# First expert mixture: tokens gathered per block from a one-hot slot table, and results scattered in token order inside the loop

**Trace summary.** One profiled execution on the slowest core, in us unless ns is written; L12 is line 12 of the kernel. 1 busy time (PEld: TensorE's weight loads), 2 busy tenths in 40 slices (PEclk: granted clock), 3 DMA queues, 4 the chain that ended last, 5 costly groups with the idle time before them and its releaser, 6 DMA issues. The chain is left out here.

```text
span 1656.5 us, 29128 instructions
## 1 busy us (share of the span) xinstructions
PE 1235.1 (75%) x10025; PEld 906.0 (55%) x10026; DVE 846.0 (51%) x1978; ACT 609.6 (37%) x1286; POOL 325.4 (20%) x316
## 2 busy tenths in 40 slices
PE   6699999760099999965894436676655579999997
PEld 6466666560055556533563324455455457778886
DVE  3546666560011111126997979999967641122222
ACT  0123333330022222212333438888846541123332
POOL 0101111004770000016740000000000027014443
PEclk9759999755599999986986555555555569999999
DMA  3420000037231111111110110000000066111110
GB/s 89 157 62 1 0 0 0 2 81 171 50 73 41 45 34 42 34 38 35 43 30 26 62 46 25 22 22 19 9 1 0 1 178 165 30 39 50 52 41 1
DMA packets 83338, 75.26 MB, mean 45 GB/s; under 512 B 23474, under 2 KB 75550, under 8 KB 82558
## 3 DMA queue, kind: packets, MB, share of 16 engines
q1 hardware_dynamic: 54148, 53.72, 11.3%
q0 software_dynamic: 21120, 14.30, 3.7%
q10 hardware_dynamic: 8000, 6.32, 1.4%
HBM read 41.93 MB, written 26.50 MB: 41 GB/s over the span
## 5 line engine op out<-in xcount | busy, mean ns | idle before, releaser
L859 DVE TENSOR_TENSOR m_hid<-m_p_a,m_silu 128x448 f32<-128x448 f32 x64 | 40.0, 624 | 311.8 <-ACT m_silu L846 311.8
L774 POOL DMA_INDIRECT expert_in<-m_xn_all,m_to_row x64 | 83.6, 1306 | 114.1 <-issue 114.1
L806 PE MATMUL m_p_y<-m_down,m_hid 128*112 128x192 f32 x512 | 87.3, 329 | 7.1 <-DVE m_hid L859 7.1
L933 POOL DMA_INDIRECT q_got<-expert_out,from_row x64 | 83.5, 1305 | 24.8 <-issue 13.6
L806 PEld LDWEIGHTS m_p_y<-m_down,m_hid 128*112 128x112 f32 x512 | 82.3, 177 | 10.9 <-DVE m_hid L859 10.9
L1947 ACT ACTIVATE r_hid<-rb_p_h,r_own 128x128 f32<-128x128 f32 x192 | 53.0, 375 | 90.0 <-PE rb_p_h L1922 90.0
L1339 PE MATMUL q_p_r<-q_y_qk,q_minus_b 128*128 128x512 bf16 x64 | 34.8, 543 | 67.1 <-ACT q_y_qk L1307 67.1
L846 ACT ACTIVATE m_silu<-m_p_g 128x448 f32<-128x448 f32 x64 | 34.8, 543 | 130.3 <-PE m_p_g L820 130.3
L798 PE MATMUL m_p_x<-ident,m_xin 112*128 112x112 f32 x128 | 16.5, 274 | 80.4 <-DMA m_xin<-expert_in 80.4
L1626 PE MATMUL q_p_s<-q_i_qk 128*128 128x1 bf16 x64 | 12.2, 191 | 78.6 <-DVE q_i_qk L1221 58.2
L1929 PE MATMUL rb_p_y<-r_down,r_hid 128*128 x384 | 70.7, 334 | 0.0
(11 more groups left out here) (381 smaller groups left out, 3117.4 us busy)
## 6 DMA issues: line engine op xcount, KB each, us to landing
m_xin<-expert_in SPq DMA_DIRECT2D x16, 336.0 KB, 3.3
expert_out<-m_y ACTq DMA_DIRECT2D x16, 336.0 KB, 2.8
r_down<-in_down SPq DMA_DIRECT2D x9, 576.0 KB
expert_in<-a_zero SPq DMA_DIRECT2D x5, 1024.0 KB
q_y_qk<-q_i_qk SPq DMA_DIRECT2D x32, 144.0 KB, 2.0
q_i_qk<-q_y_qk SPq DMA_DIRECT2D x32, 144.0 KB, 2.0
m_up<-in_up SPq DMA_DIRECT2D x16, 256.0 KB, 8.9
r_up<-in_up SPq DMA_DIRECT2D x18, 192.0 KB
```

What stands on the lines that cost most here:

```text
L774: pool.indirect_dma_start(out=g.xg[:, :], out_offset=bass.IndirectOffsetOnAxis(ap=to_row[:, k, s:s + 1], axis=0), in_=g.xn_all[:, s, :], i ...
L806: last = nc.tensor.matmul(p_y[0:TILE, t // 2, t % 2 * D:t % 2 * D + D], hid[:, (j - 1) % 2, f, t * TILE:t * TILE + TILE], down[:, (j - 1) ...
L859: nc.vector.tensor_tensor(hid[:, j % 2, f], p_a[:, f % 2, 0:SLOT], silu[:, f % 2], ALU.mult)\
L933: pool.indirect_dma_start(out=got[:, c, k, :], out_offset=None, in_=g.yg[:, :], in_offset=bass.IndirectOffsetOnAxis(ap=g.from_row[:, c, s: ...
```

**Old kernel.**

| what | value |
|---|---|
| time, median of 3 runs | 1664.99 us (1657.74 to 1665.05) |
| the profiled execution's own time / its span | 1658.38 us / 1656.5 us |
| PE busy | 1235.1 us (75%) |
| DVE busy | 846.0 us (51%) |
| ACT busy | 609.6 us (37%) |
| POOL busy | 325.4 us (20%) |
| clock granted to TensorE, mean | 0.77 |

**Reference program.**

```python
B, L, D, E, H, N, capacity = 32, 93, 192, 8, 512, 2976, 446
scores, idx = jax.lax.top_k(xf @ Wg, 2)              # xf: (2976, 192)
weights = jax.nn.softmax(scores, axis=-1)
for k in range(2):                                   # first and second choice apart
    ik = idx[:, k]
    pos = cumsum(one_hot(ik, E), axis=0) - 1         # rank of a token at its expert
    posk = take(pos, ik)
    keep = posk < capacity
    buf = full((E, capacity), N).at[ik, posk].set(arange(N), mode='drop')
    xg = xpad[buf]                                   # rows of tokens per expert
    h = einsum('ecd,edh->ech', xg, W1)
    act = h[..., :H] * silu(h[..., H:])
    ye = einsum('ech,ehd->ecd', act, W2)
    out = out.at[buf].add(where(keep, weights[:, k], 0)[buf] * ye, mode='drop')
h = h + out
```

**Change tried.** In the order of the program:

- The stage ahead zeroes two result buffers in token order (2 x 2976 rows) in place of the slot buffer (7168 rows).
- While the logits are computed, SyncE stores the normalised rows in token order to device memory, four sequences at a time.
- VectorE builds one-hot matrices from each token's slot (row in a tile of 112, and tile), and 32 bf16 products on TensorE accumulate a table of 112 x 64 that holds the token of each slot; VectorE turns it into indices. For the first choice this is done in the routing block, for the second at the start of the loop's block, ahead of the loop on TensorE and VectorE.
- In the loop GpSimd gathers the rows of each block by four indirect DMAs of 112 rows, and scatters the results of the block three before it by four more, in token order. The 64 scatters, the block loads of SyncE and the stores of ScalarE are gone.
- The results of the first choice are loaded by SyncE in eight plain DMAs and added to the residual by VectorE in blocks 12 to 15 of the loop; those of the second are loaded by one plain DMA for each group of the quantised attention. The 64 gathers there are gone, and VectorE adds once for each sequence instead of twice.

```diff
--- before.py
+++ after.py
...
-                flat = g.xg.rearrange("a c -> (a c)")
-                per = 128 * 2048
-                for k in range(0, g.SLOTS * D, per):
-                    n = min(per, g.SLOTS * D - k) // 128
-                    sp.dma_start(flat[k:k + 128 * n].rearrange("(p m) -> p m", p=128), zero[:, 0:n]).then_inc(s_fill, 16)
+                per, total, fills = 128 * 2048, B * L * D, 1
+                for k in range(0, total, per):
+                    n = min(per, total - k) // 128
+                    for yt in g.yt:
+                        fills += 1
+                        sp.dma_start(yt.rearrange("a c -> (a c)")[k:k + 128 * n].rearrange("(p m) -> p m", p=128), zero[:, 0:n])\
+                            .then_inc(s_fill, 16)
                 sp.wait_ge(s_blank, 2)
                 sp.dma_start(g.xs.rearrange("(c p) d -> p c d", p=128),
                              blank[:].unsqueeze(1).broadcast_to([128, 32, D + 2])).then_inc(s_fill, 16)
-                sp.wait_ge(s_fill, 16 * (g.XG0 + 1))
+                sp.wait_ge(s_fill, 16 * fills)
...
+                if not keep_transposed:
+                    for s in range(0, B, 4):
+                        sp.wait_ge(s_copy, s + 4)
+                        sp.dma_start(g.xd[s * L:s * L + 4 * L, :].rearrange("(s l) d -> l s d", l=L), g.xn_all[:, s:s + 4])\
+                            .then_inc(g.s_xd, 16)
...
+        one_i, one_a = sb("one_i", [L, B, TILE], BF16), sb("one_a", [L, B, 2 * E * NTL], BF16)
+        same, i_b, a_b = sb("same", [L, B, E * NTL], BF16), sb("i_b", [L, 2, B], BF16), sb("a_b", [L, 2, B], BF16)
...
+        def one_hots(v, link, k):
+
+            tt = nc.vector.tensor_tensor
+            for c in range(0, B, 8):
+                n = slice(c, c + 8)
+                spread = lambda t, size: t.unsqueeze(2).broadcast_to([L, 8, size])
+                along = lambda t, size: t.unsqueeze(1).broadcast_to([L, 8, size])
+                tt(one_i[:, n], spread(i_b[:, k, n], TILE), along(count_b[:, 0:TILE], TILE), ALU.is_equal)
+                link(tt(same[:, n], spread(a_b[:, k, n], E * NTL), along(count_b[:, TILE:TILE + E * NTL], E * NTL), ALU.is_equal))
+                nc.vector.tensor_scalar(one_a[:, n, 0:E * NTL], same[:, n], row_of[:, 0:1], None, ALU.mult)
+                tt(one_a[:, n, E * NTL:], same[:, n], spread(count_b[:, TILE + E * NTL + c:TILE + E * NTL + c + 8], E * NTL),
+                   ALU.mult).then_inc(s_hots, 1)
+
+        def token_table(te, k, table):
+
+            for s in range(B):
+                if s % 8 == 0:
+                    te.wait_ge(s_hots, 4 * k + s // 8 + 1)
+                last = nc.tensor.matmul(table, one_i[:, s], one_a[:, s], start=s == 0, stop=s == B - 1)
+            last.then_inc(s_tab, 1)
+
+        def token_indices(v, link, k, table):
+
+            v.wait_ge(s_tab, k + 1)
+            link(nc.vector.tensor_copy(empty[:], table[:, 0:E * NTL]))
+            link(nc.vector.scalar_tensor_tensor(out=found[:], in0=table[:, E * NTL:], scalar=float(L), in1=empty[:],
+                                                op0=ALU.mult, op1=ALU.add))
+            link(nc.vector.tensor_scalar(empty[:], found[:], 0.0, 1e6, ALU.is_equal, ALU.mult))
+            nc.vector.tensor_scalar(take[:, k], found[:], 1.0, 0.0, ALU.subtract, ALU.max)
+            nc.vector.scalar_tensor_tensor(out=put[:, k], in0=empty[:], scalar=-1.0, in1=found[:], op0=ALU.add, op1=ALU.add)\
+                .then_inc(s_idx[k], 1)
...
+                    token_table(te, 0, p_tab[:, 0:2 * E * NTL])
...
-                    for k in range(2):
-                        link(nc.vector.tensor_scalar(row[:, k], row[:, k], float((16 + E * k) * SLOT - 1), None, ALU.add))
+                    link(nc.vector.tensor_scalar(row[:], row[:], float(16 * SLOT - 1), None, ALU.add))
+                    link(nc.vector.tensor_scalar(tile_of[:], row[:], 1.0 / TILE, 0.5 / TILE - 0.5, ALU.mult, ALU.add))
+                    link(nc.vector.tensor_scalar(tile_of[:], tile_of[:], MAGIC, MAGIC, ALU.add, ALU.subtract))
+                    nc.vector.scalar_tensor_tensor(out=i_b[:], in0=tile_of[:], scalar=float(-TILE), in1=row[:],
+                                                   op0=ALU.mult, op1=ALU.add)
+                    link(nc.vector.scalar_tensor_tensor(out=a_b[:], in0=tile_of[:], scalar=1.0, in1=keep[:],
+                                                        op0=ALU.add, op1=ALU.mult))
+                    one_hots(v, link, 0)
                     link(nc.vector.tensor_tensor(w[:], w[:], keep[:], ALU.mult))
-                    link(nc.vector.tensor_scalar(tmp2[:], keep[:], -1e6, 1e6, ALU.mult, ALU.add))
-                    nc.vector.tensor_tensor(to_row[:], tmp2[:], row[:], ALU.add).then_inc(s_rows, 1)
-                    nc.vector.tensor_tensor(from_row[:], row[:], keep[:], ALU.mult).then_inc(s_rows, 1)
+                    token_indices(v, link, 0, p_tab[:, 0:2 * E * NTL])
...
+            table = p_y[0:TILE, 1, 0:2 * E * NTL]
...
-                    pool.wait_ge(s_rows, 2)
-
-
-                    for k in range(2):
-                        for s in range(B):
-                            pool.indirect_dma_start(
-                                out=g.xg[:, :], out_offset=bass.IndirectOffsetOnAxis(ap=to_row[:, k, s:s + 1], axis=0),
-                                in_=g.xn_all[:, s, :], in_offset=None, bounds_check=2 * E * SLOT - 1,
-                                oob_is_err=False).then_inc(s_sc[k], 16)
-                    for k in range(2):
-                        pool.wait_ge(s_sc[k], 16 * B)
+                    pool.wait_ge(g.s_xd, 16 * B // 4)
+                    for n in range(2 * E + 3):
+                        if n < 2 * E:
+                            pool.wait_ge(s_idx[n // E], 1)
+                            wait(pool, s_xt, n - 1)
+                            for t in range(NTL):
+                                tile = n % E * NTL + t
+                                pool.indirect_dma_start(
+                                    out=xin[:, n % 2, t], out_offset=None, in_=g.xd[:, :],
+                                    in_offset=bass.IndirectOffsetOnAxis(ap=take[:, n // E, tile:tile + 1], axis=0),
+                                    bounds_check=B * L - 1, oob_is_err=False).then_inc(s_xin[n % 2], 16)
+                        if n >= 3:
+                            m = n - 3
+                            pool.wait_ge(s_y, m + 1)
+                            for t in range(NTL):
+                                tile = m % E * NTL + t
+                                pool.indirect_dma_start(
+                                    out=g.yt[m // E][:, :],
+                                    out_offset=bass.IndirectOffsetOnAxis(ap=put[:, m // E, tile:tile + 1], axis=0),
+                                    in_=y[:, m % 2, t], in_offset=None, bounds_check=B * L - 1, oob_is_err=False)\
+                                    .then_inc(s_yd[m % 2], 16)
+                    for q in range(2):
+                        pool.wait_ge(s_yd[q], E * NTL * 16)
 
                 @block.sync
                 def _(sp):
-                    for n in range(2 * E):
-                        sp.wait_ge(s_sc[n // E], 16 * B)
-                        wait(sp, s_xt, n - 1)
-                        sp.dma_start(xin[:, n % 2], xg[n]).then_inc(s_xin[n % 2], 16)
+                    sp.wait_ge(g.s_xd, 16 * B // 4)
+                    for q in range(2):
+                        sp.wait_ge(s_yd[q], E // 2 * NTL * 16)
+                    for s in range(0, B, 4):
+                        sp.dma_start(g.xn_all[:, s:s + 4], g.yt[0][s * L:s * L + 4 * L, :].rearrange("(s l) d -> l s d", l=L))\
+                            .then_inc(s_back, 16)
+                    sp.wait_ge(s_back, 16 * B // 4)
 
                 @block.tensor
                 def _(te):
+                    token_table(te, 1, table)
+
                     def emit(base, j, has):
                         n = at(base, j)
                         if has(0):
-                            te.wait_ge(s_xin[j % 2], base * 8 + 16 * (j // 2 + 1))
+                            te.wait_ge(s_xin[j % 2], base * 8 * NTL + 16 * NTL * (j // 2 + 1))
...
+                            te.wait_ge(s_idx[1], 1)
...
-                            wait(act, s_yd[(j - 1) % 2], base * 8 + (j - 1) // 2 * 16)
+                            wait(act, s_yd[(j - 1) % 2], base * 8 * NTL + (j - 1) // 2 * 16 * NTL)
                             nc.scalar.copy(y[:, (j - 1) % 2].rearrange("p (b t) d -> p b (t d)", b=2),
                                            p_y[0:TILE, :, 0:2 * D]).then_inc(s_y, 1)
-                            act.wait_ge(s_y, m + 1)
-                            act.dma_start(one(yg.rearrange("c p t d -> p c t d"), m), y[:, (j - 1) % 2]).then_inc(s_yd[(j - 1) % 2], 16)
...
+                    link = chain(v, s_c2, 0, 0)
+                    v.wait_ge(s_idx[0], 1)
+                    one_hots(v, link, 1)
```

(97 more changed lines are left out.)

**Outcome.** Change in run time: -4.0%.

| | before | after |
|---|---|---|
| median of four executions | 1661.84 us (1657.74 to 1665.05) | 1597.59 us (1587.68 to 1715.34) |
| ratio, with its 95% interval | | 0.9595 (0.9522 to 0.9668) |
| the profiled execution's own time / its span | 1658.38 / 1656.5 us | 1587.68 / 1585.8 us |

Some executions of the kernels here, changed or not, take longer by up to about 120 us, and the ratios and comparisons leave them out; in the two of them that were profiled (1723.66 and 1728.11 us) the clock granted to TensorE stood at 0.50 from 60 to 430 us.

The account below looks back on a forecast made before the run. The prediction took the 32 scatters issued and landed before the first mixture's loop as the bound. 47 us less there, 7 more at the loop's end and 9 less in the quantised attention gave 49 less: 1614 us, range 1600 to 1634.

Parts of the forecast that it names:

- GpSimd was to start as before: Ahead of the first mixture's loop: routing ends near 386 us, under the weight loads, so GpSimd starts at 391 us.
- The one-hot part: In the routing block: first-choice one-hot work adds about 12 us on VectorE and TensorE.
- 47 us were to go from the path ahead of the loop: Before the first mixture's loop: four gathers replace 32 scatters, first transpose near 403 us, 47 us less.
- Landing: Ahead of the first transpose: the four gathers' rows take some 5 us to land.
- The period of a block was to hold: In the first mixture's loop: eight indirect DMAs take GpSimd 13 to 15.5 us, within the 17.17 us block period.
- The rival in which they bound the loop: In the loop: indirect DMAs cost 2.7 us, not 1.6; 70 us more, ending near 1684 us; chance of slower 0.03.
- 7 us more were forecast at the loop's end: At the first mixture loop's end: four scatters issue and land in place of one store, about 7 us more.
- 9 us less were forecast in the quantised attention: In the quantised attention: VectorE loses four adds per eight groups, 1.4 us each, and gather waits; 9 us less.

**Why the prediction was too small.**

The main cause of the measured outcome is the one that was forecast: four indirect DMAs instead of 32 stand ahead of the first mixture's loop. From GpSimd's first indirect DMA to TensorE's first transpose 59.9 us passed before and 9.9 us after. With 28 gathers put back ahead of the loop the transpose came 36.3 us later and the kernel took 34.1 us more; the rest of the 50 us are the slower issue of the old scatters of 93 rows (10.5 us for 32 of them) and the load of the block that stood behind the scatters (3.2 us).

- **GpSimd was to start as before, since routing and the one-hot part end under SyncE's loads of expert weights: right.** The one-hot part was estimated at 12 us and took 9.7 (routing ends 64.7 us behind the start of the logits instead of 55.0); in the trace the routing block's VectorE work ends at 373.0 us and the last weight load is issued at 378.0 us. The margin was 5 us.
- **47 us were to go from the path ahead of the loop: 49.7 to 51.3 us went.** Landing had been put at 5 us; the first block's last gather was issued by 386.4 us and the transpose began at 389.2 us.
- **The period of a block was to hold, with eight indirect DMAs in it: right.** 17.19 us against 17.17. GpSimd is busy 10.3 us of it for the eight DMAs, less than the 13 to 15.5 us assumed, because those of 112 rows cost 0.94 to 1.00 us where those of 93 rows had cost 1.30. The rival in which they bound the loop would have needed more than 2.1 us each with the gap between them.
- **7 us more were forecast at the loop's end: 5.6 to 5.8 us.** With the results stored and fetched as before the loop took 285.0 and 285.9 us, against 290.7.
- **9 us less were forecast in the quantised attention: this term was mis-sized, and is the step that failed.** It measured 18.5 us: 17.2 in the projection block (125.3 to 108.1 us) and 1.3 in the block ahead. With the results stored and fetched as before the two blocks took 125.2 and 127.3 us, and 22.6 instead of 21.4 us, so the term belongs to this half of the change. The prediction's own numbers did not add up to 9: 1.4 us of adds for each of eight groups are 11.2 us, and VectorE's waits for gathered rows stood beside them; that GpSimd's issue lengthens VectorE's operations was not in it at all. The runs part the 17.2 us so. With both adds kept but plain loads the block took 116.7 us, so moving the adds is worth 8.6 us. With 64 unread gathers added to that it took 119.2 us, so 2.5 us go with GpSimd's issue alone. Up to the 125.3 us of before 6.0 us remain; the traces divide them into 2.47 us of VectorE's busy time and 3.56 us of its idle time, and no run of its own shows the cause.
- **The sum.** With the measured terms, 51.3 - 5.6 + 18.5 - 0.3 = 63.9 us (the 0.3 us are the rest of the program between the projection block and the second mixture's loop), against 49. Of the 15 us between them 9.5 come from the quantised attention, 4.3 from the way in and 1.4 from the loop's end.
- **The time itself.** That the medians say 64 us too is in part luck. The means behind the ratio are 67 us apart, in another comparison the changed kernel with more zeros stored was 3.4% faster than the unchanged one (about 57 us), and the fastest executions on record are 49 us apart. The times cannot decide between 49 and 64 us; the stages can, since each term was found in at least two traces of the changed way and, for the way out, in three of the old one.

What part the way in and the way out have: with the results stored and fetched as before and only the gathers per block, the fastest execution took 1599.5 us, against 1587.3 us for the whole change. The traces of that kernel give the way out 13.6 to 14.8 us net; the rest of the gain is the way in.

There was a trap in the traces: the changed kernel's profiled execution began the logits 10.2 us earlier than that of before. It is not the change. Profiled executions with the same code up to there began them anywhere from 308.3 to 320.8 us, with TensorE's clock at 0.50 until about 100 us in one and until 125 us in another, and a changed kernel that zeroes as many bytes as the old one ran in 1587 us as well as in 1600 us. The 3.2 us more in the second mixture's loop go with the clock too: it stood at 0.64 and 0.69 in the loop's first two stretches of 10 us after the change, and at 0.67 and 1.00 before it. That loop took 186.8 to 186.9 us in five of the eight traces and 189.9 to 190.0 in three, and kernels with the change are in both groups.

**What to carry to other kernels.**

Count the indirect DMAs that must be issued before the first consumer can start: here each cost GpSimd 1.3 us (112 rows) to 1.6 us (93 rows) with the gap behind it, so making the consumer's own order the unit of the gather (four DMAs for the first block) was worth 50 us, while those inside the loop did not lengthen its period, since 10.3 us of issue fit under a 17.2 us block. When a stage is bound by an engine, add up its operations and the waits of that engine in that stage before naming one number, and ask whether another engine will be the one waited for once they are gone (here ScalarE, 9.1 us). Before crediting a change with a shift ahead of it, look at the granted clock there in more than one execution.

**What the runs showed of the hardware.**

- An indirect DMA of 112 rows mostly occupied GpSimd for 0.94 to 1.00 us and one of 93 rows for 1.29 to 1.31 us, more for fewer rows; the medians from issue to landing are 3.2 us (gather) and 2.4 us (scatter) for 112 rows, and 4.1 and 3.9 us for 93. The Trainium skill, DMA: Bandwidth & Descriptors, section "Why a DMA increments its semaphore by 16 and not by 1", says that a DMA is spread over the largest number of engines up to 16 that divides the outer dimensions of both its sides. By the partition counts alone that would be, as an estimate from the page, at most 16 for 112 partitions and 3 for 93. The longer landing of 93 rows would fit, but no run here shows on how many engines an indirect DMA ran, and none changed the count of rows alone.
- The gathers that GpSimd issued while VectorE built the one-hot matrices took 1.61, 1.65 and 1.69 us (the first beside them 1.19), the next one, with VectorE waiting, 0.99 us; with 28 more gathers the first four took 1.19, 1.60, 1.65 and 1.68 us and those behind them 0.98 to 0.99. The other way round, two of VectorE's one-input operations on 93x256 bf16 took 0.52 us there instead of 0.28, and in the projection block VectorE's normalising operation took 372 ns with GpSimd idle, 423 ns beside unread gathers and 441 ns before the change, while its adds, with two tensor inputs, stayed at 404 to 410 ns. The Trainium skill, SBUF — State Buffer, section "SBUF: two separate sides", says that the two engines share one pair of ports, locked for a whole instruction, which VectorE takes when it runs an operation in a two-port mode, or one with two inputs in SBUF against a GpSimd operation that reads SBUF. The longer gathers and the longer one-input operations agree with the lock. The adds, with two inputs in SBUF, were not longer, so the last case was not seen here; no run shows which VectorE operation held a gather up.
- TensorE's clock stood at 0.50 from 85 to 125 us in one execution, with TensorE busy for 39.5 of these 40 us, and rose before 100 us in another of nearly the same code, which goes with a start of the logits 10.2 us earlier. In two executions it stood at 0.50 from 60 to 430 us, with TensorE busy for 356 to 357 of the 370 us. No run here shows what decides it.
